# Order of VectorE's and ScalarE's work within a step of linear attention, and an output bias over 128 rows

**Profiler page.** How to read it: one execution, slowest core, us unless ns; L and a number is a source line. 1 busy time by engine, 2 the same in 40 slices (tenths; PEclk the granted TensorE clock), 3 DMA queues, 4 the chain that set the end, 5 groups by cost and what they waited for, 6 DMA issues and landing times.

```text
span 833.7 us, 19312 instructions
## 1 busy us (share of the span) xinstructions
PE 746.8 (90%) x5580; PEld 708.5 (85%) x5581; DVE 516.3 (62%) x1273; ACT 446.6 (54%) x1048; POOL 425.0 (51%) x388
## 2 busy tenths in 40 slices
PE   5897796978877985897999999999999999999992
PEld 4787786877777874777999999999999999999992
DVE  5675977767667568765556555565555656556550
ACT  5997865455554421114555555655556555565550
POOL 5257773627277547000555546555464554645544
PEclk9999989899989987698999999999999999999996
DMA  6245553424334324256777777777777677777753
GB/s 189 79 133 150 162 172 110 163 76 134 124 130 156 110 94 159 77 187 194 168 183 162 187 168 165 181 162 182 174 169 182 159 185 164 173 185 157 185 93 39
DMA packets 74578, 125.53 MB, mean 151 GB/s; under 512 B 8994, under 2 KB 32548, under 8 KB 74532
## 3 DMA queue, kind: packets, MB, share of 16 engines
q1 hardware_dynamic: 46132, 85.69, 32.6%
q0 software_dynamic: 27168, 37.70, 24.2%
q10 hardware_dynamic: 1232, 1.57, 0.6%
HBM read 78.86 MB, written 46.07 MB: 150 GB/s over the span
## 4 chain that ended last, share of the span: by engine, by line
PE 76%; ACT 7%; DVE 7%; issue 5%; DMA 2%; POOL 2%; SPq 0%; POOLq 0%; ACTq 0%; DVEq 0%
PE ps_h L1121 24%; PE ps_y L1121 24%; PE ps_o L1121 6%; PE ps_kq L1121 6%; PE ps_g L1162 4%; PE ps_x L1285 4%; PE ps_t L1210 2%; PE ps_t L1132 2%; PE ps_o L1228 2%; ACT xa L588 1%; DVE qs L919 1%; ACT kqf L609 1%; ACT kqf L601 1%; POOL rows_by_expert L536 1%; ACT kqf L620 1%
## 5 line engine op out<-in xcount | busy, mean ns | idle before, releaser
L569 POOL DMA_INDIRECT out<-ys,token_u x142 | 234.2, 1650 | 264.1 <-issue 99.8
L1121 PE MATMUL ps_y<-w2s,hts 128*128 x1704 | 220.9, 286 | 0.0
L1121 PE MATMUL ps_h<-xgs,w1b 128*128 128x256 f32 x1704 | 214.1, 282 | 2.8 <-DVE xgs L1081 2.8
L1121 PEld LDWEIGHTS ps_h<-xgs,w1b 128*128 128x128 f32 x1704 | 207.5, 190 | 3.4 <-DVE xgs L1081 3.4
L1121 PEld LDWEIGHTS ps_y<-w2s,hts 128*128 128x128 f32 x1704 | 208.2, 191 | 0.0
L536 POOL DMA_INDIRECT rows_by_expert<-xa,slot_u x124 | 132.0, 1064 | 89.1 <-DVE slot_u L857 44.4
L1092 DVE TENSOR_TENSOR w1b<-w1raw,w1b 128x512 fp32r<-128x512 f32 x142 | 97.5, 687 | 126.7 <-ACT w1b L704 126.7
L715 ACT ACTIVATE ys<-ps_y,factor 128x256 f32<-128x256 f32 x142 | 59.6, 471 | 131.4 <-PE ps_y L1121 131.4
L1121 PE MATMUL ps_kq<-wkq,xns 128*128 128x264 f32 (+1 forms) x768 | 117.0, 303 | 7.1 <-ACT logits L615 3.7
L1121 PEld LDWEIGHTS ps_kq<-wkq,xns 128*128 128x128 f32 x768 | 104.0, 195 | 13.6 <-issue 5.5
L1086 DVE SCALAR_TENSOR_TENSOR hts<-ps_h,hts 128x512 fp32r<-128x512 f32 x142 | 97.0, 683 | 5.1 <-ACT hts L709 5.1
(11 more groups left out here) (155 smaller groups left out, 787.1 us busy)
## 6 DMA issues: line engine op xcount, KB each, us to landing
w1raw<-in_L_ffn_W SPq DMA_DIRECT2D x71, 512.0 KB
xg<-rows_by_expert SPq DMA_DIRECT2D x71, 266.0 KB, 3.3
xr<-in_L_attn_x SPq DMA_DIRECT2D x32, 256.0 KB, 3.6
out<-xr SPq DMA_DIRECT2D x32, 256.0 KB, 2.5
xt<-in_L_attn_x SPq DMA_DIRECT2D x15, 512.0 KB
wraw<-in_L_ffn_W SPq DMA_DIRECT2D x14, 256.0 KB, 3.0
out<-ys,token_u POOLq DMA_INDIRECT x142, 4.4
rows_by_expert<-xa,slot_u POOLq DMA_INDIRECT x124, 2.9
```

What stands on the lines that cost most here:

```text
L569: pool.indirect_dma_start(out_tokens, bass.IndirectOffsetOnAxis(ap=token_u[:, k, s:s + 1], axis=0), ys[:, k, s], None, compute_op=ALU.add) ...
L1121: ins = nc.tensor.matmul(out, stationary(s_), moving(m_), start=first and i == 0, stop=last and i == len(PASSES) - 1)
```

**Old kernel.**

- time, median of 3 runs: 837.38 us
- profiled execution, its own time: 835.38 us
- span of the profiled execution: 833.7 us
- mean granted TensorE clock: 0.945
- TensorE matmul busy: 746.8 us (90%)
- TensorE weight load busy: 708.5 us (85%)
- VectorE busy: 516.3 us (62%)
- ScalarE busy: 446.6 us (54%)
- GpSimd busy: 425.0 us (51%)
- PE's share of the chain that ended last: 76%

**Computes.**

```python
xn = layernorm(x)
q = elu(xn @ Wq.T + bq) + 1;  k = elu(xn @ Wk.T + bk) + 1;  v = xn @ Wv.T + bv
kv = einsum('bthd,bthe->bhde', k, v)
denom = einsum('bthd,bhd->bth', q, k.sum(axis=1))
attn = (einsum('bthd,bhde->bthe', q, kv) / clip(denom, 1e-6)) @ Wo.T + bo
probs = softmax(xn @ Wg); topw, topi = top_k(probs, 2); topw = topw / sum(topw)
combine = sum(one_hot(topi, 8) * topw)
h = relu(einsum('nd,edf->enf', xn, W1)); y = einsum('enf,efd->end', h, W2)
out = x + attn + einsum('ne,end->nd', combine, y)
```

**Change tried.** VectorE does the rests of queries and the two additions at the head of a step, ahead of the key and query sum of the tile before and of the routing; steps of the tail (`at >= TT`) keep them further back. `copy_sums`, `mask_kv`, `rest_of_xn` and `rest_of_m` come ahead of routing. ScalarE does what depends on TensorE's work of the step in front (sums, turned matrices, `leading_q`, `leading_xn`, `gate_exp`) ahead of the key and query parts. The output bias, two rows before, lies in a tile of 128 rows that is zero below them, and one product over both halves of a pair (2 x 256 columns) adds it.

```diff
--- before.py
+++ after.py
@@ -99,8 +99,8 @@
         wvs = sb(c, "wvs", [P, HALVES, C])
         wos = sb(c, "wos", [P, HALVES, C])
         bv_c = sb(c, "bv_c", [P, HALVES])
-        bo_both = sb(c, "bo_both", [2, C], F32R)
-        ones_two = sb(c, "ones_two", [2, P], F32R)
+        bo_both = sb(c, "bo_both", [P, C], F32R)
+        ones_all = sb(c, "ones_all", [P, P], F32R)
         head_mask = sb(c, "head_mask", [P, P])
         kqf = sb(c, "kqf", [P, KRING + QRING * TILES, C])
         xr = sb(c, "xr", [P, XR, 2, C])
@@ -274,7 +274,7 @@
             body(BLOCKS // STEP, BLOCKS % STEP, True)
 
         SLOTS = TT + NT + 17
-        CONSTS, ROUTE_CONSTS = 4, 20
+        CONSTS, ROUTE_CONSTS = 5, 20
         ADDS = 16 * SUB
 
         def sequence_end(x):
@@ -450,6 +450,7 @@
             pool.memset(minus_half[:, :], -0.5).then_inc(consts_ready, 1)
             pool.memset(over_c[:, :], 1.0 / C).then_inc(consts_ready, 1)
             pool.memset(bias_row[:, C:KG], 0.0).then_inc(consts_ready, 1)
+            pool.memset(bo_both[:, :].bitcast(F32), 0.0).then_inc(consts_ready, 1)
             pool.wait_ge(built, 2)
             pool.affine_select(out=ident[:, :], in_=ident[:, :], compare_op=ALU.not_equal, fill=1.0, base=0,
                                pattern=[[-1, P]], channel_multiplier=1).then_inc(consts_ready, 1)
@@ -475,7 +476,7 @@
             by_head = head_mask[:, :].rearrange("p (h d) -> p h d", d=D)
             pool.affine_select(out=by_head, in_=by_head, compare_op=ALU.is_ge, fill=0.0, base=0,
                                pattern=[[-D, P // D], [0, D]], channel_multiplier=1).then_inc(built2, 1)
-            pool.memset(ones_two[:, :].bitcast(F32), 1.0).then_inc(route_consts, 1)
+            pool.memset(ones_all[:, :].bitcast(F32), 1.0).then_inc(route_consts, 1)
             inverse_deviation(1)
             pool.wait_ge(built2, 1)
             pool.affine_select(out=by_head, in_=by_head, compare_op=ALU.is_ge, fill=0.0, base=D - 1,
@@ -658,32 +659,32 @@
             act.wait_ge(proj_made, 1)
             nc.scalar.copy(wkq[:, HI], staged).then_inc(proj_hi, 1)
             act.wait_ge(bo_in, 16)
-            nc.scalar.copy(bo_both[:, :], bo_raw[:, :]).then_inc(bo_hi, 1)
+            act.wait_ge(consts_ready, CONSTS)
+            nc.scalar.copy(bo_both[0:2, :], bo_raw[:, :]).then_inc(bo_hi, 1)
             normalize(1, range(TILES))
 
             for at in range(SLOTS):
                 n, t = at // TILES, at % TILES
                 s, v = sequence_end(at)
                 w, u = unit(at)
-                if at < TT:
-                    key_parts(at)
-                    copy_logits(at)
-                    query_parts_of(at)
-                    exponential(at)
                 if s is not None and v == 2:
                     copy_sums(s)
                 if s is not None and v == 4:
                     copy_turned(s)
                 if s is not None and v == 8:
                     leading_m(s)
+                if w is not None and u == (1 if w < UNITS - 1 else 0):
+                    gate_exp(w)
                 g = attention(at, LEAD)
                 if g is not None:
                     leading_q(g)
-                if w is not None and u == (1 if w < UNITS - 1 else 0):
-                    gate_exp(w)
                 if at < TT:
                     if t == 1 and n + 1 < GROUPS:
                         leading_xn(n + 1)
+                    key_parts(at)
+                    copy_logits(at)
+                    query_parts_of(at)
+                    exponential(at)
                     if at % 2 == 0 and at // 2 < CHUNKS:
                         leading_ffn(at // 2)
                     if t > 1 and n + 2 < GROUPS:
@@ -945,7 +946,7 @@
             dve.wait_ge(proj_hi, 1)
             nc.vector.tensor_tensor(wkq[:, LO], staged, wkq[:, HI].bitcast(F32), ALU.subtract).then_inc(proj_split, 1)
             dve.wait_ge(bo_hi, 1)
-            nc.vector.tensor_tensor(bo_low[:, :], bo_raw[:, :], bo_both[:, :].bitcast(F32), ALU.subtract).then_inc(bo_lo, 1)
+            nc.vector.tensor_tensor(bo_low[:, :], bo_raw[:, :], bo_both[0:2, :].bitcast(F32), ALU.subtract).then_inc(bo_lo, 1)
             tile_stats(2, range(TILES))
             tile_moments(2)
 
@@ -1014,36 +1015,47 @@
                 s, v = sequence_end(at)
                 w, u = unit(at)
                 last_unit = w == UNITS - 1
+                tail = at >= TT
+                g = attention(at, REST) if not tail else None
+                if g is not None:
+                    rest_of_q(g)
+                g = attention(at, ADD) if not tail else None
+                if g is not None:
+                    add_attention(g, 0)
+                g = attention(at, ADD, 1) if not tail else None
+                if g is not None:
+                    add_attention(g, 1)
                 if 0 <= at - 1 < TT:
                     key_query(at - 1)
+                if s is not None and v == 2:
+                    copy_sums(s)
+                if s is not None and v == 6:
+                    mask_kv(s)
+                if at < TT and t == 2 and n + 1 < GROUPS:
+                    rest_of_xn(n + 1)
+                if s is not None and v == 8:
+                    rest_of_m(s)
                 if w is not None and u == 0:
                     top_half(w, 1)
                     pick(w)
-                if s is not None and v == 8:
-                    rest_of_m(s)
                 if w is not None and u == (0 if last_unit else 1):
                     weights(w)
                 if w is not None and u == (1 if last_unit else 2):
                     slots(w)
-                if s is not None and v == 2:
-                    copy_sums(s)
-                g = attention(at, REST)
-                if g is not None:
-                    rest_of_q(g)
-                if at < TT and t == 2 and n + 1 < GROUPS:
-                    rest_of_xn(n + 1)
-                g = attention(at, ADD)
-                if g is not None:
-                    add_attention(g, 0)
-                g = attention(at, SCALE) if at >= TT else None
-                if g is not None:
-                    invert(g)
-                    scale(g)
-                g = attention(at, ADD, 1)
-                if g is not None:
-                    add_attention(g, 1)
-                if s is not None and v == 6:
-                    mask_kv(s)
+                if tail:
+                    g = attention(at, REST)
+                    if g is not None:
+                        rest_of_q(g)
+                    g = attention(at, ADD)
+                    if g is not None:
+                        add_attention(g, 0)
+                    g = attention(at, SCALE)
+                    if g is not None:
+                        invert(g)
+                        scale(g)
+                    g = attention(at, ADD, 1)
+                    if g is not None:
+                        add_attention(g, 1)
                 if at < TT:
                     if t == 2 and n + 3 < GROUPS:
                         tile_stats(n + 3, range(TILES))
@@ -1055,7 +1067,7 @@
                 g = attention(at, WEIGH)
                 if g is not None:
                     weigh(g)
-                g = attention(at, SCALE) if at < TT else None
+                g = attention(at, SCALE) if not tail else None
                 if g is not None:
                     invert(g)
                     scale(g)
@@ -1224,12 +1236,12 @@
                 else:
                     pe.wait_ge(o_added, 2 * g)
                 bank, parts = out_bank(g, pair), query_parts(g)
+                nc.tensor.matmul(bank, ones_all[:, :], bo_both[:, :].unsqueeze(1).to_broadcast([P, 2, C]), start=True, stop=False)
                 for a_ in range(2):
-                    nc.tensor.matmul(bank[:, a_], ones_two[:, :], bo_both[:, :], start=True, stop=False)
                     cols = slice((2 * pair + a_) * P, (2 * pair + a_ + 1) * P)
                     for h in range(HALVES):
                         ins = product(bank[:, a_], lambda j: parts[:, j, h, cols], lambda j: ms[:, g // GB % 2, j, h],
-                                      False, h == HALVES - 1)
+                                      False, a_ == 1 and h == HALVES - 1)
                 ins.then_inc(o_ready, 1)
 
             pe.wait_ge(consts_ready, CONSTS)
```

**Forecast.** TensorE was taken to bound the attention stage, waiting for VectorE at a reduced clock. From 837.4 us, 27 (half of 53) and 3 for the bias were subtracted, giving 807, rounded to 808 us; range 794 to 825.

**Outcome.** Faster: a run takes 7.0% less time than it did.

The changed kernel takes 778.41 us (median of 4 runs, 777.39 to 778.87), beside 836.82 us before (4 runs too, 836.12 to 838.11): a ratio of 0.930, 95% interval 0.928 to 0.932.

What follows compares the result with a forecast made beforehand.

Steps and rivals of the forecast that it cites:

- The waits for VectorE: Attention stage: TensorE waits 33.5 us for queries' rests (17.4), additions (11.6) and tokens' rests (4.5), behind other VectorE work.
- The halving: Attention stage: only half of the 53 us counted, 27 us, since VectorE, busy 70%, will keep part of the period.
- half-speed stretches: Attention stage, behind the waits: TensorE at mean clock 0.90, some 10% of 200 us, roughly 20 us more.
- The bias: Output projection: one product of 512 columns instead of two of 256 saves 0.1 us in 32 pairs, 3 us.
- The rival that a 2-row product keeps the clock down: Theory B of the follow-up experiments: the 2-row bias product costs much more by lowering TensorE's clock; no chance given.
- the larger memset: Memset for the bias change: claimed to cost well under 1 us.
- the way to the other side: An early addition or rest holds VectorE; some 12 groups each gain about 1 us wait: 845 us; slower 0.04.
- The expert stage: Behind the attention stage: claimed unchanged by the edit, with TensorE 98% busy.

**Why the direction was right and the size was wrong.**

**The waits for VectorE were the right place, and most of them went.** The prediction was that the queries' rests, the additions and the tokens' rests hold TensorE up by 33.5 us because they stand behind other work in VectorE's order. In the kernel with both new orders and the old 2-row bias these waits are 5.9 us, and in the changed kernel, whose groups are shorter, 12.6 us (4.8, 4.4 and 3.4). With the orders and the 2-row bias the kernel took 795.2 us, 41 us below the 836.3 us of before: the orders are the main cause of the 58 us. Neither does it alone: with ScalarE's order put back the changed kernel takes 793.9 us, with VectorE's put back 800.5 us, 15.5 and 22 us above 778.4. With the 17 us for the bias put back, these single parts add to 54 of 58 us. ScalarE's part doesn't come through TensorE's wait for the queries' rests, which is 5.2 us with its order put back and 4.8 us in the changed kernel; through which waits it does come was not taken apart.

**The halving was wrong.** The two terms, waits of 33.5 us and half-speed stretches of some 20 us, were cut to half, 27 us in all, because VectorE, busy 70% of this stage, would keep part of the period. Measured are 41 us, three quarters of the 53. Over seven groups of 512 tokens, between the same two turns of new tokens, the orders alone bring 35.4 of them (153.9 to 118.5 us), and TensorE's own time says how: its idle time fell from 25.1 to 0.6 us, nearly all of it, and its busy time for the same matmuls from 128.8 to 117.9 us, as the granted clock rose from 0.92 to 1.00. VectorE kept no such part: its work in seven groups is 104 to 109 us before and after, 14.8 to 15.5 us a group, and with the whole change the group takes 16.0 us. A share of 70% is room, not a limit: the bound was to be had by dividing VectorE's busy time by the number of groups (108.5 / 7 = 15.5 us, beside a period of 22.0), and by the same for TensorE (18.4 us at the clock of before, 16.8 at full clock). VectorE's idle time before was waiting that the order itself made: from 100 to 300 us it waited 25.9 us for ScalarE's exponential at the head of its steps, in the changed kernel 3.1 us.

**The clock followed the waits, and its term was too large.** Before, three of the four turns that had waited 2.83 to 4.17 us for the rests ran their eight transposes in 1.94 us, the fourth and the four with shorter waits in 1.06 to 1.07: 1.2 GHz against 2.4 GHz. In the changed kernel no turn of new tokens behind 110 us waits longer than 1.74 us, and all eight take 1.03 to 1.07 us. The Trainium skill, "TensorE: Matmul & The Clock Gate" (What's actually happening), says that the clock is set by how busy TensorE has been; by that rule fewer gaps bring the clock back too, and the trace agrees (0.92 to 1.00). The prediction had this, at 20 us over the stage; the 10.9 us of busy time above are what the seven groups gave back. The sum also has a small slip: 837.4 - 27 - 3 is 807.4 and rounds to 807, not 808.

**The bias was the second error: 3 us said, 17 to 19 us measured.** The term took 0.1 us in each of 32 pairs for one product fewer. The number of products was nearly nothing: over 128 rows with two products of 256 columns the kernel took 779.5 us, with one of 512 columns 778.4. Over 2 rows it took 795.2 us with two products and 786.7 with one. What costs is the height, each time the stream changes between 2 and 128 rows. The trace shows 0.31 us from a 2-row product to the next and then 0.91 us for six products; at 128 rows 0.12 and 0.70, so 0.40 us for each 2-row product at full clock. Over the seven groups TensorE is busy 10.7 us longer with 28 such products, 0.38 us each, but these groups take only 6.4 us longer (118.5 against 112.1), for without them TensorE sits idle 4.9 us in place of 0.6. Behind the seven groups, up to the first turn of gathered tokens, it is 8.4 us for the other 36. The 0.31 us from one start to the next stood in the profile before. Left out was that other products of 256 columns had 0.12 us there, so that most of it was no streaming, and that the load of the 2-row weights began together with its matmul, while others began 0.12 us ahead of theirs (kernel before, matmuls and then weight loads):

```profile
206.07 0.38 PE L1228 MATMUL ps_o<-bo_both,ones_two 2*128 2x256 f32 x1
...
207.19 0.59 PE L1162 MATMUL ps_g<-xa,kqf 128*128 128x257 f32 x2
...
206.07 0.18 PEld L1228 LDWEIGHTS ps_o<-bo_both,ones_two 2*128 2x128 f32 x1
...
207.07 0.52 PEld L1162 LDWEIGHTS ps_g<-xa,kqf 128*128 128x128 f32 x3
```

The rival that a 2-row product keeps the clock down has fallen for these groups: with both orders and the 2-row bias the granted clock is 1.00 over all seven, with TensorE busy 117.9 of 118.5 us. Where TensorE has gaps, some of the bias's worth may still come through the clock, which no run separates: behind the seven groups the clock is 0.86 with 2 rows and 0.91 with 128, and beside the old orders the 128-row bias raised it from 0.92 to 0.94 in them. Why no load starts early at the change of height no run isolates. The Trainium skill, "TensorEngine Tiling (Array Packing)" (Key Properties), states that "Changing tiling mode (not just tile) drains the TensorE". The trace agrees as far as it goes, if 2 rows count as a smaller mode: one change in, one out, and together 0.40 us. Other heights weren't tried.

**The cost of the larger memset and the way to the other side.** The memset of 128 x 256 took 0.31 us, at 1.3 us, and held nothing up. The fear that an addition put first would hold VectorE until TensorE delivers came true only in part: with both orders and the 2-row bias VectorE waits 17.3 us for the projection from 100 to 300 us (9.4 before), and that kernel is still 41 us faster; in the changed kernel it waits 6.4 us.

**What was left as it was.** The tail behind the last tiles keeps TensorE waiting 14.0 us for scaled queries (7.6 us of it in one piece). Before, two waits of this kind made 9.1 us. The orders did little here: from the last turn of new tokens to the first of gathered ones it was 108.5 us before, 105.9 with the orders alone, 97.5 with the whole change. The expert stage is unchanged: TensorE is busy 97% of it before (380 to 830 us; the prediction said 98%), and its products h and y are busy 214 and 221 us before and after.

**What to carry to other kernels.**

Take the busy time of each engine in a stretch of equal periods and divide it by their number: that, not the busy share, is the bound on what a better order can reach, and idle time that only order makes can go almost whole, as TensorE's did here (25.1 to 0.6 us). In each step let an engine first do what releases the engine that bounds, and check that what it needs is made by then, which may ask for a new order in a second engine as well. Where the profile puts a wait down to no engine, look at what ended just before it did. Read the start-to-start time of every small matmul in a stream of full-height ones: if it is far above that of equal columns (here 0.31 us beside 0.12), try padding its rows with zeros to full height before thinking about how many there are.

**What the runs showed of the hardware that was not expected.**

- A matmul over 2 rows in a stream of matmuls over 128 rows costs 0.40 us more of TensorE's time than the same over 128 rows (1.22 against 0.82 us from one bias product to the next), at full clock, with six 256-column products between them in both. The 2-row weight load itself is not longer: 181 ns, beside 188 ns over 128 rows.
- Zero rows cost nothing that shows: a product over 128 rows of which 126 are zero has its next one start 0.12 us behind it for 256 columns, as the products of full rows do (0.70 us for six).
- One 512-column product (0.23 us to the next, 183.90 to 184.13 us) and two of 256 columns (0.12 us each) take TensorE the same time.
